# Attention with a triangular solve: the second tile's residual from the first tile as one product per head

## What was changed

Before, each quarter of the second tile forms its own part from the first tile: 32 columns of `e_t` against the 16 channels of `u1`, accumulated in the same place with the part from the earlier quarters of its own tile. Now the first quarter's step forms that part for all 128 rows of the tile, with 128 columns of `e_t`, in another half of the used bank; it stays there, and the later quarters only add the part from their own tile. VectorE reads the residual of the second tile from the new place.

```diff
@@ residual on VectorE
-                    src = bank(SOLVE_BANK[gr])[rows, 0:HG * D].rearrange("p (h d) -> p h d", d=D)
+                    src = bank(SOLVE_BANK[gr])[rows, t * HG * D:(t + 1) * HG * D].rearrange("p (h d) -> p h d", d=D)
@@ residual on TensorE
-                        dst = bank(SOLVE_BANK[gr])[rows, i * D:i * D + D]
-                        if t:
-                            mm = nc.tensor.matmul(dst, e_t[:, 0, h, P + Q * q:P + Q * q + Q], u1[:, 0, h, 0:D], start=True,
-                                                  stop=(q == 0), tile_position=(0, Q * q))
-                        if q:
+                        if t and q == 0:
+                            mm = nc.tensor.matmul(bank(SOLVE_BANK[gr])[:, HG * D + i * D:HG * D + i * D + D], e_t[:, 0, h, P:2 * P],
+                                                  u1[:, 0, h, 0:D], start=(i == 0), stop=False, skip_group_check=True)
+                        else:
                             lo = 2 * P * t + Q * q
+                            dst = bank(SOLVE_BANK[gr])[rows, t * HG * D + i * D:t * HG * D + i * D + D]
                             mm = nc.tensor.matmul(dst, e_t[0:Q * q, 0, h, lo:lo + Q], u1[0:Q * q, t, h, 0:D], start=(t == 0),
-                                                  stop=True, tile_position=(0, Q * q))
+                                                  stop=True, tile_position=(0, Q * q), skip_group_check=True)
```

## What the kernel has to compute

```python
s = jnp.where(strict, jnp.einsum('bihd,bjhd->bhij', k, k) * scale, -jnp.inf)
p = softmax_over_earlier(s)                     # strictly lower triangular
L = p * beta.transpose(0, 2, 1)[..., None]
u = jax.scipy.linalg.solve_triangular(L + eye, v, lower=True)   # 256 x 256 per head
attn = jax.nn.softmax(jnp.where(causal, q @ k.T * scale, -jnp.inf), axis=-1)
o = jnp.einsum('bhij,bhjd->bihd', attn, u).reshape(B, T, HID) @ Wo
```

## Where the time went without the edit

| what | before |
|---|---|
| time, median of 3 runs | 1044.86 us (1041.34 to 1052.36) |
| profiled execution, time | 1044.56 us |
| profiled execution, span | 1042.8 us |
| TensorE matmul busy | 736.1 us (71%) |
| VectorE busy | 613.3 us (59%) |
| ScalarE busy | 304.8 us (29%) |
| line 803 matmul, 512 instructions | 57.5 us |
| line 807 matmul, 768 instructions | 69.9 us |
| line 821 matmul, 896 instructions | 50.8 us |

### Profiler output for the unedited kernel

How to read it: one execution, slowest core, us unless ns; L and a number is a source line. 1 busy time by engine, 2 the same in 40 slices (tenths; PEclk the granted TensorE clock), 3 DMA queues, 4 the chain that set the end, 5 groups by cost and what they waited for, 6 DMA issues and landing times. The chain is left out here.

```text
span 1042.8 us, 16347 instructions
## 1 busy us (share of the span) xinstructions
PE 736.1 (71%) x5441; PEld 541.7 (52%) x5441; DVE 613.3 (59%) x1698; ACT 304.8 (29%) x723; POOL 183.9 (18%) x156
## 2 busy tenths in 40 slices
PE   3576797769878988958972999999637672000195
PEld 1445686558657877846861555555325451000084
DVE  3689777747787775125773333333247876888413
ACT  1646531455138315012420233333222210100100
POOL 0202002100110000000265144444410001232201
PEclk9766656875678557567995799999959976555588
DMA  3034000610043007009522264444333000000001
GB/s 111 1 102 137 2 2 2 191 51 2 1 136 96 1 6 224 2 21 377 195 76 95 73 150 78 74 82 71 42 126 119 1 0 0 0 0 0 1 1 40
DMA packets 62224, 70.09 MB, mean 67 GB/s; under 512 B 5696, under 2 KB 56368, under 8 KB 62144
## 3 DMA queue, kind: packets, MB, share of 16 engines
q1 hardware_dynamic: 53840, 58.41, 17.9%
q0 software_dynamic: 8304, 10.64, 6.1%
HBM read 34.62 MB, written 34.17 MB: 66 GB/s over the span
## 5 line engine op out<-in xcount | busy, mean ns | idle before, releaser
L1456 PE MATMUL ps<-l0f_wgu,l0f_xbt 128*128 x188 | 95.0, 628 | 0.0
L1433 POOL DMA_INDIRECT sums<-l0f_yw,l0f_xb x47 | 72.8, 1549 | 114.4 <-ACT l0f_yw L1355 94.2
L1392 DVE TENSOR_SCALAR l0f_uc<-ps 128x256 f32<-128x256 f32 x47 | 19.9, 424 | 102.1 <-PE ps L1456 102.1
L807 PE MATMUL ps<-l0a_u,l0a_e_t 32*32 32x16 f32 (+2 forms) x768 | 69.9, 210 | 1.9 <-ACT l0a_u L458 1.9
L614 DVE TENSOR_TENSOR l0a_invt<-l0a_inv,l0a_low 128x110 f32<-128x110 f32 (+35 forms) x244 | 67.1, 316 | 2.1
L672 POOL COPY l0a_right<-l0a_left 128x512 bf16<-128x512 bf16 x24 | 24.1, 1048 | 237.1 <-DVE l0a_left L521 237.1
L803 PE MATMUL ps<-l0a_u,l0a_e_t 128*32 128x16 f32 x512 | 57.5, 217 | 6.4 <-ACT l0a_u L458 6.3
L807 PEld LDWEIGHTS ps<-l0a_u,l0a_e_t 32*32 32x32 f32 (+2 forms) x768 | 54.8, 141 | 9.3 <-issue 4.7
L544 DVE TENSOR_REDUCE l0a_rowmax<-ps 128x2 f32<-128x512 f32 x64 | 44.2, 691 | 23.9 <-PE ps L750 23.2
L450 ACT ACTIVATE l0a_e_nat<-ps,l0a_negmax 128x256 f32<-128x256 f32 (+1 forms) x128 | 51.8, 452 | 10.9 <-DVE l0a_negmax L550 10.8
L747 PE MATMUL ps<-l0a_masks,l0a_identb 128*128 128x256 bf16 x128 | 47.7, 373 | 10.1 <-ACT l0a_e_nat L450 8.9
(11 more groups left out here) (362 smaller groups left out, 1664.1 us busy)
## 6 DMA issues: line engine op xcount, KB each, us to landing
rows_x<-blank SPq DMA_DIRECT2D x4, 4914.0 KB, 18.6
l0f_wgu<-in_L_ffn_gate_up_proj SPq DMA_DIRECT2D x8, 1024.0 KB, 10.7
l0f_xb<-rows_x SPq DMA_DIRECT2D x47, 136.5 KB, 2.1
l0f_wd<-in_L_ffn_down_proj SPq DMA_DIRECT2D x8, 512.0 KB, 11.5
sums<-blank SPq DMA_DIRECT2D x8, 288.0 KB, 13.7
l0f_wgu<-sums SPq DMA_DIRECT2D x8, 256.0 KB, 3.9
l1m_wv<-in_L_ffn_w_v SPq DMA_DIRECT2D x1, 2048.0 KB, 9.7
l1m_wo<-in_L_ffn_o_weights SPq DMA_DIRECT2D x1, 2048.0 KB, 15.0
```

What stands on the lines that cost most here:

```text
L807: mm = nc.tensor.matmul(dst, e_t[0:Q * q, 0, h, lo:lo + Q], u1[0:Q * q, t, h, 0:D], start=(t == 0), stop=True, tile_position=(0, Q * q))
L1433: pool.indirect_dma_start(g["sums"][j % 2], at, y[:, j % YS, :], None, compute_op=ALU.add).then_inc(added[j % 2], 16)
L1456: mm = nc.tensor.matmul(bank(j % 2), xbt[:, j % 2, k, :], gu_flat[:, bass.ds(e * (4 * F) + k * 2 * F, 2 * F)], start=False, stop=(k == CC ...
```

## Measured

The edit hardly moved the run time (-0.44%).

The changed kernel takes 1041.43 us (median of 14 runs, 1038.8 to 1044.63), against 1045.98 us for the kernel before in the same comparison (14 runs). The ratio is 0.9956, with a 95% interval of 0.9937 to 0.9975: a gain of less than half a per cent, where 3% was forecast. The profiled span falls from 1042.8 to 1038.2 us, and the granted clock over the span hardly moves (0.744 to 0.746).

A forecast was written before the change was run, and what follows sets the result against it. TensorE was taken to set the attention stage's pace where the change acts, with VectorE taking over in the first two passes. Gains of 13 + 11 + 8 = 32 us from 1044.86 gave about 1013 us, between 1000 and 1028.

The forecast's parts named there:

- one term: First quarter's product in the second tile, loading 128 columns in place of 32: about 2.5 us more at half clock.
- the pace of one narrow instruction: 32-column products in the second tile's solve: 1.89 us by 32, 59 ns each, assumed mostly the load.
- taking turns between the two kinds of products: Later quarters of the second tile: alternating first-tile and own-tile products seemed dear, 7.06 us a quarter, not twice 1.89.
- 5.2 us for each of the three later quarters: Second tile without the alternation: a quarter should cost about 1.8 us, 5.2 us less, three times 15.6.
- not 13: Last pass, nothing beside the solve: a gain of about 13 us, all on the path.
- 11 us for the third pass: Pass with only scores beside it: 11 us gain, since VectorE has 57.33 us of work in 77.00.
- 4 us for each of the first two passes: VectorE's 4.68 us projection wait comes back; two quarters' gain is hidden, the longer first product takes some: 4 us each.
- Its strongest rival: Numerators' stretch: clock falls from 0.92 to half, some 11 us in each of three passes, 1045 us; within 1% had 0.08.

## Looking back

### Why the prediction was wrong

The forecast was 1013 us; measured were 1041.43, about 28 us more. The main cause is one term. The product that makes the first tile's part for all four quarters was taken to add 2.5 us to the last pass, with no figure of its own in the other three. It adds 5.1 us to each pass (7.0 us for 32 instructions at half clock, where the quarter's own 32 columns took 1.9), and on the path in all four, which is 20 us. When this product alone was made as four products of 32 columns, each into its own 32 output partitions, with the same work at the same place in the program, the kernel took 1021.14 us, 0.9731 (0.9692 to 0.977) of the kernel before. With the later quarters' columns left out of that product, the changed kernel took 1024.31 us. The rest of the miss is a quarter that had less to lose than was counted, and savings that fell beside VectorE's work.

Point by point:

- The forecast took the pace of one narrow instruction, 59 ns, to be mostly the load of its 32 columns, and the 128 columns to cost 2.5 us more in a pass. This is the step that failed. The 2.5 does not follow from the premise: four times the columns at that pace would be up to 5.7 us more (three times 1.89). The wide instruction's pace is 219 ns (7.01 us by 32), 3.7 times a narrow one's 59, so little of the narrow one's time is a fixed part. The Trainium skill, TensorE: Matmul & The Clock Gate, LDWEIGHTS, has a load's time go with its columns and not with its rows. The trace agrees in the ratio, 3.7 for four times the columns, and sets of 64, 96 and 128 rows with 32 columns took 1.89 us alike. But the columns set the cost only where one product follows another into the same output partitions: four narrow products into different sets of 32 output partitions took 8.0 us in four passes where the wide ones took 27.9. The Trainium skill, TensorEngine Tiling (Array Packing), Key Properties, says that different tiles load and multiply in parallel; this run agrees.

- The forecast held that taking turns between the two kinds of products is what makes a later quarter cost 7.06 us. Right. With the same products of the kernel before sorted by kind, the third quarter fell from 6.9 to 3.9 us and the kernel to 1031.33 us (0.9834 of the kernel before), without the wide product. With all products of the later quarters at 96 or 128 rows and still in turns, a quarter took 3.5 us. The engine loses about 0.1 us at half clock where the next product has another row size (128 against 32 or 64).

- It counted 5.2 us for each of the three later quarters, 15.6 in a pass. Too much by one term. The fourth quarter's own products contract 96 rows, which makes no change of size against 128; before, it took 3.5 us (442.45 to 445.97) and so could lose only 1.7. The first of the three quarters could not be taken for all. The sum for a pass at half clock is 5.2 + 5.2 + 1.7 - 5.1 = 7.0 us, not 13; the last pass got 7.4 (24.9 to 17.5 us from the first quarter's residual to the last solution).

- It counted 11 us for the third pass. The pass lost 3.6 in the profiled execution: it handed on its inverted blocks 2.7 us later, though it had begun 0.9 earlier. The added 5.1 us stand ahead of VectorE's inversion work, which starts at 361.85 us in place of 357.90. What the later quarters saved, 12 us of TensorE's time, stands beside that work, and TensorE spent part of it waiting for VectorE, 4.57 and 2.48 us; only 1.2 us came back. About 2.1 of the 3.6 us are a stop of TensorE whose reason the profile does not show, so that without it the pass would have lost about 1.5 us and got back 3.3. Room in VectorE's average (57.33 us of work in 77.00) said nothing of these steps, where its work comes in one run.

- It counted 4 us for each of the first two passes. Together they gained nothing (0.7 us lost, 0.6 gained). In the second, the second quarter's saving came back as shorter waits of VectorE (4.68 to 1.35 us for the projection), but the same pass had lost as much in its first quarter, ahead of the same engine: the inversion work began 4.6 us later than before.

- Its strongest rival was that the clock falls in the stretch in which TensorE makes the products for the softmax numerators. This came about in part: the granted clock was 0.81 in place of 0.91 in the first and third pass, at a cost of 0.6 and 0.8 us, and unchanged in the second. In these two passes the first products of the stretch were still at half clock (0.4 us each, where before they took 0.28); why stays open. The forecast's price for a full fall was itself too small: 16.08 us of TensorE work at 0.92 would be 29.6 us at 0.50, 13.5 more and not 11.

The passes of the profiled execution add up: -0.7 + 0.6 - 3.6 + 7.4, with 0.9 us that were there before the first pass, is 4.6 us, and the span fell by 4.6.

### What to carry to other kernels

In this kernel a small f32 product was priced by the pace of a run of its like, and a wider one by its columns; joining narrow products that go to different output partitions into one wide product made them slower, since the narrow ones overlap and the wide one does not. Sort small products so that those with the same row size follow each other. And before a saving is counted, look for what stands ahead of the next engine's long run of work and what stands beside it: time added ahead of it was paid in full here, and of the time saved beside it only the part came back in which that engine had been waiting.

### What the runs showed of the hardware that was not expected

- Four products with 128 rows and 32 columns, into four different sets of 32 output partitions, take the time of one: at half clock 128 instructions took 1.91 us in the third pass (8.0 us in four passes), where 32 of them into one set took 1.89 us.
- A change of row size between two small f32 products costs about 0.1 us at half clock, between 128 and 64 rows as between 128 and 32; 96 rows after 128 cost nothing that shows.
- TensorE stood still in the middle of the solve for 0.7 to 2.4 us at a time, none to three times in an execution, with nothing in the profile that it waited for: never in the kernel before, once in the changed one and three times with four narrow products, one execution each.
